# A Perceiver layer: ternary weight chunks transposed by DMA, and quantised twelve chunks ahead

**Profile.** How to read it: one execution, slowest core, us unless ns; L and a number is a source line. 1 busy time by engine, 2 the same in 40 slices (tenths; PEclk the granted TensorE clock), 3 DMA queues, 4 the chain that set the end, 5 groups by cost and what they waited for, 6 DMA issues and landing times.

```text
span 1175.3 us, 20288 instructions
## 1 busy us (share of the span) xinstructions
PE 1095.8 (93%) x7612; PEld 783.9 (67%) x7612; DVE 694.7 (59%) x1255; ACT 502.7 (43%) x840; POOL 291.5 (25%) x155
## 2 busy tenths in 40 slices
PE   4999999999999999999999988888788999999998
PEld 3788888899998888889996433333333455554454
DVE  5444444444333355544627889998899855555552
ACT  3434344431113333332115767666667644444441
POOL 2200000000033110114533444444444522222220
PEclk9899999999999999999999999999999999999999
DMA  7000010015105201113214211121111223333321
GB/s 232 28 28 28 27 40 31 18 37 179 53 20 210 69 19 36 35 55 108 77 50 180 72 54 54 56 69 54 54 54 54 86 75 108 108 107 107 103 75 37
DMA packets 60320, 84.83 MB, mean 72 GB/s; under 512 B 3505, under 2 KB 48561, under 8 KB 60017
## 3 DMA queue, kind: packets, MB, share of 16 engines
q1 hardware_dynamic: 60272, 84.16, 22.8%
HBM read 71.31 MB, written 12.58 MB: 71 GB/s over the span
## 4 chain that ended last, share of the span: by engine, by line
PE 55%; issue 31%; POOL 8%; DVE 3%; ACT 1%; DMA 1%; POOLq 0%; SPq 0%; ACTq 0%; DVEq 0%
PE pj L922 16%; PE pj L717 15%; PE pj L534 12%; PE tr L513 6%; POOL acc L445 6%; PE sc L601 3%; POOL wpair L427 1%; POOL tern L458 1%; PE pj L873 1%; PE sc L583 1%; DMA ctxnat<-in_ctx 1%; DVE xt_lo L1269 1%; PE sc L521 0%; DMA xs<-in_x 0%; DVE stats L1298 0%
## 5 line engine op out<-in xcount | busy, mean ns | idle before, releaser
L922 PE MATMUL pj<-hsplit,ternT 128*128 128x512 f16 x1024 | 226.1, 379 | 0.0
L458 POOL TENSOR_TENSOR tern<-ratio,gscale 128x1024 bf16<-128x1024 bf16 x64 | 122.2, 1910 | 330.7 <-DVE ratio L1427 330.7
L717 PE MATMUL pj<-wpair,ot_hi 128*128 128x256 f32 x1024 | 189.0, 286 | 3.3 <-POOL wpair L427 1.7
L922 PEld LDWEIGHTS pj<-hsplit,ternT 128*128 128x128 bf16 x1024 | 99.5, 98 | 113.7
L534 PE MATMUL pj<-xt_hi,wpair 128*128 128x512 f32 x512 | 161.5, 408 | 1.9 <-DVE xt_lo L1269 1.9
L717 PEld LDWEIGHTS pj<-wpair,ot_hi 128*128 128x128 f32 x1024 | 160.1, 193 | 3.9 <-POOL wpair L427 1.9
L873 PE MATMUL pj<-xf_lo,ternT 128*128 128x512 f16 x512 | 154.5, 381 | 0.0
L873 PE MATMUL pj<-xf_hi,ternT 128*128 128x512 f16 x512 | 154.5, 381 | 0.0
L717 PE MATMUL pj<-wpair,ot_lo 128*128 128x256 f32 x512 | 145.3, 284 | 0.0
L1420 DVE TENSOR_REDUCE gsum<-wb 128x16 f32<-128x1024 bf16 x64 | 77.6, 1213 | 67.8 <-ACT wb L1086 67.5
L1175 ACT ACTIVATE ternT<-tr,up 128x128 bf16<-128x128 bf16 x256 | 69.5, 386 | 97.4 <-PE tr L513 97.4
(11 more groups left out here) (141 smaller groups left out, 1634.8 us busy)
## 6 DMA issues: line engine op xcount, KB each, us to landing
wf<-in_L_ffn_W_fc SPq DMA_DIRECT2D x32, 512.0 KB, 3.3
wf<-in_L_ffn_W_proj SPq DMA_DIRECT2D x32, 512.0 KB, 4.0
xs<-in_x SPq DMA_DIRECT2D x2, 2048.0 KB, 13.6
wnat<-in_L_xattn_Wq SPq DMA_DIRECT2D x8, 512.0 KB, 3.3
wnat<-in_L_xattn_Wout SPq DMA_DIRECT2D x8, 512.0 KB, 3.3
xs<-in_x SPq DMA_DIRECT2D x4, 1024.0 KB, 9.7
wnat<-in_L_attn_w_qkv SPq DMA_DIRECT2D x8, 512.0 KB, 4.1
residual_spill<-xs SPq DMA_DIRECT2D x1, 4096.0 KB, 13.6
```

The source lines that it names most:

```text
L458: nc.gpsimd.tensor_tensor(tern[u][:, :, :], ratio[:, :, :], gscale[u][:, :].unsqueeze(2).to_broadcast([P, GR, GROUP]), ALU.mult).then_inc( ...
L717: last = nc.tensor.matmul(part, ot[op][:, k, i * P:(i + 1) * P], wpair[pair % 2][:, :, wp, k, :], start=(k == 0 and op == wp and i % 2 == ...
L922: last = nc.tensor.matmul(pj[s][n][:, :], ternT[u][:, k, :], hsplit[:, blk, part, n * BANK:(n + 1) * BANK], start=(blk == 0 and part == 0) ...
```

**Starting point.**

| | before |
|---|---|
| median of 3 runs | 1177.36 us (1176.14 to 1177.75) |
| span of the profiled execution | 1175.3 us |
| PE busy | 1095.8 us (93%) |
| DVE busy | 694.7 us (59%) |
| ACT busy | 502.7 us (43%) |
| POOL busy | 291.5 us (25%) |
| DMA, mean over the span | 72 GB/s |

**Task.**

```python
def _ternary_weight(w, group_size):            # group_size = 64
    wb = w.astype(jnp.bfloat16)
    wg = wb.reshape(-1, group_size)
    scale = jnp.clip(jnp.mean(jnp.abs(wg), axis=-1, keepdims=True), 1e-08, None)
    q = jnp.clip(jnp.round(wg / scale), -1.0, 1.0)
    qs = (q * scale).reshape(w.shape).astype(w.dtype)
    return w + jax.lax.stop_gradient(qs - w)
...
x = x + _L0_xattn_ref(_layernorm(x), ctx_512, Wq, Wkv_expand, Wout)   # x: 16 x 64 x 1024
x = x + _L0_attn_ref(_layernorm(x), w_qkv, b_qkv, w_fc, b_fc)
w1 = _ternary_weight(W_fc, 64)                 # 4096 x 1024
h = jnp.square(jax.nn.relu(jnp.einsum('bsd,hd->bsh', x, w1)))
hn = h * jax.lax.rsqrt(jnp.mean(jnp.square(h), -1, keepdims=True) + eps)
w2 = _ternary_weight(W_proj, 64)               # 1024 x 4096
x = x + jnp.einsum('bsh,dh->bsd', hn, w2)
```

**Patch.** Each finished chunk `tern` is stored to a DRAM tensor (`keep_ternary`), and `load_ternary` brings it back transposed with `dma_start_transpose` into one of four `ternT` buffers. The PE transposes and the ACT copies from PSUM go. For the second matrix the scaling by `up2`, which ACT did in its copy, becomes an in-place multiply on POOL (`scale_hidden`). Quantising begins in the self-attention rounds (chunk t-1 in round t) and stays AHEAD = 12 chunks ahead of the matmuls. `row_powers` treats four chunks at once. All these DMAs are issued by SP in one order (`feed`). Loops over chunks are unrolled.

```diff
@@ SP @@
+            def keep_ternary(c):
+                if c >= CHUNKS:
+                    return
+                sp.wait_ge(tern_ready, c + 1)
+                load_w(tern_kept[c], tern[c % 2][:, :, :].rearrange("p g w -> p (g w)"), tern_stored[c % 2])
+            def load_ternary(c):
+                if c >= CHUNKS:
+                    return
+                done = c - RING
+                if 0 <= done < HB:
+                    sp.wait_ge(proj_done, PROJECTIONS + done + 1)
...
+                sp.wait_ge(tern_stored[c % 2], 16 * (c // 2 + 1))
+                sp.dma_start_transpose(ternT[c % RING][:, :, :], tern_kept[c]).then_inc(ternT_in[c % RING], 16)
...
+            def feed(c):
+                if c > 0:
+                    load_ternary(c + RING - 1)
+                load_wf(c + AHEAD + 2)
+                keep_ternary(c + AHEAD - 1)
...
+            for c in range(HB):
+                feed(c)
@@ POOL @@
+            def scale_hidden(c):
+                d, q = divmod(c - HB, Q)
+                part = ternT[c % RING][:, :, :]
+                pool.wait_ge(ternT_in[c % RING], 16 * (c // RING + 1))
+                nc.gpsimd.tensor_tensor(part, part, up2[:, q * KD:(q + 1) * KD].unsqueeze(2)
+                                        .to_broadcast([P, KD, P]), ALU.mult).then_inc(ternT_scaled, 1)
...
-            with pool.Fori(1, HB // 2) as j:
-                for u in range(2):
-                    accumulate_square(j * 2 + (u - 2))
-                    scale_ternary(j * 2 + (u + 2), u)
...
+            for c in range(CHUNKS - 2):
+                if 2 <= c < HB + 2:
+                    accumulate_square(c - 2)
+                if c + 2 >= HB:
+                    scale_hidden(c + 2)
+                if c + AHEAD < CHUNKS:
+                    scale_ternary(c + AHEAD, c % 2)
@@ PE @@
-            def hidden_block(c, u):
-                wait_transposed()
-                ternary_transposes(c + 1, 1 - u)
+            def hidden_block(c):
                 wait_if(pe, h_relu, c - 1)
-                hidden_product(u, (0, 1))
+                hidden_product(c, (0, 1))
@@ ACT @@
+                to_bf16(t, u)          # in self_round
-            def take_ternary(u):
-                copy_group(ternT[u][:, :, :], lambda v: v.rearrange("p (a c) -> p a c", a=KD),
-                           lambda t: t[:, :].bitcast(BF16))
...
+            for c in range(HB):
+                if c > 0:
+                    high(c - 1)
+                to_bf16(c + AHEAD + 1, (c + 1) % 2)
+                if c > 0:
+                    square(c - 1)
+                if c > 1:
                     act.wait_ge(h_low, c - 1)
-                take_hidden(c, u)
+                take_hidden(c, c % 2)
@@ DVE @@
                 if hidden:
-                    row_powers(c, u)
+                    link(nc.vector.tensor_tensor(gsq[:, :], gscale[u][:, :], gscale[u][:, :], ALU.mult))
+                    link(nc.vector.reduce_sum(bound[:, par(c % 4)], gsq[:, :], AX_X))
+                    if c % 4 == 3:
+                        row_powers(slice(c - 3, c + 1))
@@ DVE, self_round @@
                 sum_probs(1, t - 1)
+                quantise(t - 1, 1 - u, True)
@@ DVE, first matrix @@
-                    quantise(j * 2 + (u + 2), u, True)
-                    low_hidden(j * 2 + (u - 1), 1 - u)
+            quantise(AHEAD - 1, 1, True)
+            for c in range(HB):
+                if c > 0:
+                    low_hidden(c - 1, (c - 1) % 2)
+                quantise(c + AHEAD, c % 2, c + AHEAD < HB)
+            low_hidden(HB - 1, 1)
```

More of the change, by code:

```diff
@@ L196, in perceiver_layer @@
         sq = at("sq", WB + 12288, [P, T], F32)
-        ternT = [at(f"ternT{u}", WB + 16384 + 2048 * u, [P, KD, P], BF16) for u in range(2)]
+        yT = at("yT", WB + 4096, [P, T], F32)
+        ternT = [at(f"ternT{r}", o, [P, KD, P], BF16) for r, o in enumerate((WB + 16384, WB + 18432, CX, CX + 2048))]
         wf = [at("wf0", WB + 20480, [P, D], F32), at("wf1", CX + 4096, [P, D], F32)]
@@ L217, in perceiver_layer @@
         x_pair = [sem(f"x_pair{j}") for j in range(4)]
-        x_back, x_spilled = sem("x_back"), sem("x_spilled")
+        x_spilled = sem("x_spilled")
         kdup_in, out_done = sem("kdup_in"), sem("out_done")
         wf_in = [sem(f"wf_in{u}") for u in range(2)]
+        column_back = [sem(f"column_back{u}") for u in range(2)]
+        tern_stored = [sem(f"tern_stored{u}") for u in range(2)]
+        ternT_in = [sem(f"ternT_in{r}") for r in range(4)]
+        ternT_used, ternT_scaled = sem("ternT_used"), sem("ternT_scaled")
         tr_full = [sem(f"tr_full{b}") for b in range(2)]
@@ L330, in _, with load_wf @@
             sp.dma_start(bias_wide[:, :], bfc.partition_broadcast(P)).then_inc(bias_wide_in, 16)
-            for u in range(2):
-                load_w(wf[u][:, :], rows_of(w1, u), wf_in[u])
-            with sp.Fori(2, NB) as t:
-                sp.wait_ge(w_split, t + 1)
[L336 to L342, removed]
+            def load_wf(c):
+                if c >= CHUNKS:
+                    return
+                d, q = divmod(c - HB, Q)
+                wait_if(sp, wb_ready, c - 1)
+                load_w(wf[c % 2][:, :], rows_of(w1, c) if c < HB else w2[cols(d), q * D:(q + 1) * D], wf_in[c % 2])
@@ new lines, in load_w_block @@
+            def load_w_block(t):
+                sp.wait_ge(w_split, t + 1)
+                load_w(wnat[:, :, :], cols_of(wqkv, t) if t < NB else cols_of(wfc, t - NB), wnat_in)
+            for c in range(2):
+                load_wf(c)
+            for t in range(2, NB):
+                load_w_block(t)
+                load_wf(t)
+                if t > 2:
+                    keep_ternary(t - 3)
+            load_w_block(NB)
+            load_wf(NB)
+            keep_ternary(NB - 3)
+            load_w_block(NB + 1)
@@ L344, in _ @@
+            load_w_block(NB + 2)
             sp.wait_ge(q_ready, 2 * NB)
             sp.wait_ge(x_spilled, 16)
+            keep_ternary(NB - 2)
             for j in range(4):
                 back(xd, spill, j)
[L348 to L352, removed]
+                if j == 0:
+                    load_w_block(NB + 3)
+            load_w_block(NB + 4)
@@ new lines, in _ @@
+            load_wf(NB + 1)
+            load_w_block(NB + 5)
+            load_wf(NB + 2)
+            for j in range(1, 4):
+                keep_ternary(NB - 2 + j)
+                if j < 3:
+                    load_w_block(NB + 5 + j)
+                if j < 3:
+                    load_wf(NB + 2 + j)
+            sp.wait_ge(y_full, 2 * STEPS - 2)
+            for c in range(2):
+                load_ternary(c)
+            load_wf(AHEAD + 1)
+            keep_ternary(AHEAD - 2)
+            sp.wait_ge(bias_added, 4)
@@ L353, in _ @@
+            for c in range(2, RING):
+                load_ternary(c)
             sp.wait_ge(x_added, 2)
             sp.dma_start(spill, xd[:, :, :]).then_inc(x_spilled, 16)
[L355 to L362, removed]
+            def feed(c):
[3 more added lines that the diff above has]
+                keep_ternary(c + AHEAD - 1)
@@ L364, in reload @@
             def reload(d):
-                sp.dma_start(x2[:, :, cols(d)], spill[:, :, cols(d)]).then_inc(x_back, 16)
-            for q in range(Q):
-                load_w2(0, q)
+                sp.dma_start(x2[:, :, cols(d)], spill[:, :, cols(d)]).then_inc(column_back[d % 2], 16)
+            for c in range(HB):
+                feed(c)
             sp.wait_ge(h_relu, HB)
@@ L372, in _ @@
             reload(0)
[L373 to L376, removed]
+            for d in range(NB):
                 for q in range(Q):
[L378 to L381, removed]
+                    feed(HB + d * Q + q)
+                if d > 1:
+                    sp.wait_ge(x_added, d + 1)
+                if d > 0:
+                    reload(d)
+                if d > 1:
+                    sp.dma_start(out_rows[:, :, cols(d - 2)], x2[:, :, cols(d - 2)]).then_inc(out_done, 16)
             sp.wait_ge(x_added, NB + 1)
@@ L460, in scale_ternary @@
                                         ALU.mult).then_inc(tern_ready, 1)
+            def scale_hidden(c):
+                d, q = divmod(c - HB, Q)
+                part = ternT[c % RING][:, :, :]
+                pool.wait_ge(ternT_in[c % RING], 16 * (c // RING + 1))
+                nc.gpsimd.tensor_tensor(part, part, up2[:, q * KD:(q + 1) * KD].unsqueeze(2)
+                                        .to_broadcast([P, KD, P]), ALU.mult).then_inc(ternT_scaled, 1)
             def split_out(t):
                 split_low(out_weights(t), wnat, t + 5 * NB + 2)
+            for b in range(2, NB + 2):
+                split_low(wt[b % 2], wnat, b + (4 * NB + 2))
+                if b > 2:
+                    scale_ternary(b - 3, (b + 1) % 2)
             pool.wait_ge(bias_wide_in, 16)
@@ L472, in _ @@
             split_out(4)
+            scale_ternary(NB - 1, 1)
             split_out(5)
```

(125 more changed lines are left out.)

42 lines of the change are left out of this document (26 added, 16 removed).

**Forecast.** The prediction took a loop of DVE and POOL to bound the first matrix and PE the second. From 1177 us it took 54 for the first matrix and 17 for the second, added 10 for attention: 1116 us, range 1088 to 1165.

**Outcome.** The kernel needs nearly the same time, 0.35% more.

The changed kernel takes 1181.02 us in the median (1178.44 to 1181.46) against 1177.36 us; the ratio to before is 1.0035, with a 95% interval of 1.0024 to 1.0045. A change that moves much work has moved the time by 3.7 us, the wrong way.

A forecast was written before the change was run, and what follows sets the result against it.

The forecast's parts named there:

- 54 us saved in the first matrix: First matrix: a chunk falls from 9.2 to 7.5 us, near PE's floor, over 32 chunks, saving 54 us.
- 17 us saved in the second: Second matrix: PE's ternary transposes go, 0.55 us in each of 32 chunks, saving 17 us; POOL's extra multiply fits.
- 10 us lost in attention: Attention: some eleven quantisings move to where DVE is about half busy, lengthen its turn and may cost 10 us together.
- The step that failed: Attention: PE almost always busy, DVE about half, so the moved quantisings may cost only 10 us together.
- this second failed step: First matrix: the split slips in between POOL's two operations, so DVE comes to about 7.5 us a chunk.
- The row powers: First matrix, on DVE: three quarters of most row powers go, all for the last twelve steps, about 1.2 us.
- the tie to PE's transposes: First matrix: the change removes the tie of DVE's loop to PE's transposes; no separate size given.
- The rival: Both matrices: transposing DMA sets the pace at an assumed 10 us a chunk, ending near 1280 us; slower given 0.19.

**Why the prediction was wrong.**

The forecast was 1116 us: the 1177 us of before, less 54 us saved in the first matrix, less 17 us saved in the second, and 10 us lost in attention. Each term had the right sign and none the right size: the attention part lost 25 us more than forecast, the first matrix gave 29 us less, the second 10 us less. With the attention term alone at its measured size the sum would have been 1141 us, with the first matrix alone 1145 us, both still faster than before; all three together make 1180 us.

| term | forecast | measured, by stage of the profiles |
|---|---|---|
| quantisings moved into attention and output projection | +10 us | +34.9 us |
| first matrix | -54 us | -25.2 us |
| second matrix | -17 us | -7.1 us |

**Main cause: the quantising was put into a ring that had no room for it.** The kernel is no faster because the attention part lost 35 us, which cancels the 32 us that the feed-forward part gained. The step that failed read that DVE is only about half busy in attention and took 10 us for the moved quantising, a price worked out from no row. DVE was indeed busy 42 of 80 us. But the rounds go through DVE in a closed ring (low half of the output, row sums, next round's mask, copy of the probabilities, PE's products, output again), and this ring had about half a microsecond to spare in 18.8 us. With 4.2 us of quantising between row sums and mask the round took 23.8 us, and DVE's ring, not PE, set it. From the first scores to the first matrix PE stood idle 22.8 us longer than before, and its work took 12.1 us longer, at a granted clock of 0.94 instead of 0.99 in the mean; the prediction had no term for the clock. With this DVE work alone left out the kernel took 1145.1 us instead of 1181.0 us, and the stages from the first scores to the first matrix 244.1 instead of 279.1 us, against 244.2 us before. With the same work moved into DVE's wait for the exponentials the kernel took 1149.2 us.

**First matrix: the forecast let the split slip in between POOL's operations.** By this second failed step, the larger in us, DVE's split of each hidden block (the low half of the product) would no longer be held by POOL, and a chunk would take 7.5 us; it takes 8.4. The row powers became cheaper and the tie to PE's transposes went, as forecast, but POOL's sum of squares still holds the pace, in two ways. DVE's instructions are held while it runs. The split did come down, from 3.05 to 2.32 us in the mean (1.22 us where nothing holds it), but in its place the quantising's ratio and scale and a row-power operation were held, some 27 us in the 220 us looked at. And ACT's square of the block waits for the sum ahead of the relu that frees PSUM for PE; PE waited 32.4 us for that relu. With the sum cut to 64 of 1024 columns a chunk took 6.9 us and the stage 227.5 instead of 269.6 us. With only the square moved behind the relu the stage took 257.0 us, so the wait on ACT is the smaller part. The forecast saw DVE end 1.07 us after POOL and drew the right mechanism from it, but took the kinder order of the two engines.

**Second matrix: the steady gain was nearly right, the entrance was not counted.** The forecast took 0.55 us per chunk; from the fifth chunk on it is 7.6 - 7.1 = about 0.45 us, 12 us in all. The first four chunks give 5 us of it back: they take 36.0 us against 31.1 before, because POOL has the last sums of squares, its part of the quantising and the new scaling at once. With the sum cut down the first three ran at 6.9 us.

**The rival was not what happened.** A transposing DMA slow enough to set the pace was the strongest way to the other side. The transposing DMA landed in 3.4 us in the median, against 6.9 us that PE needs per chunk, and PE never waited for it. The Trainium skill, page "VectorE: DVE Perf Modes", section "The three transpose paths", gives 1309 ns for one 128 x 128 block through the DMA; eight blocks one after the other would be an estimated 10.5 us by that figure. The trace has a whole chunk of eight blocks in 3.4 us, and the measurement decides. The time went to the slower side by the quantising in attention, which the prediction had priced at 10 us of its 35.

**What to carry to other kernels.**

An engine that is half idle has room only where its idle time is not part of a ring that comes back to it: before moving work there, follow one round from an instruction to its next occurrence and look for the slack on that path, here about half a microsecond of 18.8. Then choose the place in program order, since the same 4.2 us cost 35 us of the kernel after the row sums and 4 us in the wait for the exponentials. Running further ahead does not help a loop in which the same engines must still do one piece per step; there, look at which of their instructions hold each other.

**What the runs showed of the hardware.**

- A very small DVE operation can be held by POOL: scaling 128 x 16 group sums took 1.08 us instead of 0.17 us while POOL added 128 x 1024 elements. The group sums, a reduction of 128 x 1024, took 1.21 us beside the same sum and beside none.
- POOL held the row powers' integer operations on 128 x 4 elements, and did not on 128 x 1. In the kernel before, the first two of them, on 128 x 1, took 0.15 us in all 32 executions, also with POOL's product running (766.94 us, product from 766.69 to 768.59). In the first matrix of the changed kernel, four chunks at once, the first took 1.68 us beside POOL's product and the second 2.28 us beside its sum; both took 0.17 us in the attention round of the kernel with the quantising moved, where POOL was idle. No run changes the number of elements alone.
- The holding goes both ways: POOL's sum itself took 3.33 instead of 2.35 us where DVE's split was under way as it started.
- From 420 us on, PE waited for DVE once in each attention round, 3.1 to 5.7 us, and in each of these rounds TensorE was granted its lower level, 1.2 GHz, for a part (0.57 in the mean from 430 to 434 us, after the wait that ended at 429.36). Where the waits were gone, with the quantising left out, the granted clock of the stretch from 388 to 515 us was 1.00. In the first matrix before, PE waited 49.9 us in 29 waits of at most 2.6 us, at a granted clock of 0.99; in the changed kernel 32.4 us in 14 waits of up to 3.9 us, at 0.95.
